# Feed-forward pipeline: three counts moved to ScalarE, the low part of x and the flag's matmul moved in their slots, the spare output bank from tile 10 on

### What is the reference?

```python
def ffn(x):                       # x: 2048 x 512
    z = x @ ternary(W_syn).T + b_syn            # 2048 x 2048
    thresh = top_k(z, 204)[..., -1:]            # per token
    hidden = where(z >= thresh, relu(z), 0)
    out = hidden @ ternary(W_out).T + b_out
    return layernorm(x + out, gamma, beta)

x = x + 0.5 * ffn(layernorm(x))
x = x + attention(layernorm(x))   # 16 heads of 32, causal, scores in full precision
x = x + 0.5 * ffn(layernorm(x))
```

### What was edited?

Four things, in both passes. The table of counts on VectorE loses slot 4's one, one of slot 5's two and slot 7's; ScalarE makes them. VectorE's order in a slot begins with the update, and up to slot 8 the low part of x comes right behind it, ahead of the counts, the ternary weights and the selection. TensorE's matmul over the flags goes behind `mm1`'s chunk 3 in slots 7 and 8, where it was behind chunk 2. The output of the even tiles 10, 12 and 14 goes to the free bank of z, in place of that of the odd tiles 11, 13 and 15, so that tile 10 waits for tile 8's residual and not for tile 9's.

```diff
-        ON_DVE = {4: (1,), 5: (1, 3), 6: (1, 3), 7: (3,)}
+        ON_DVE = {5: (1,), 6: (1, 3)}
...
         def out_bank(i):
 
-            return zP[:, 0:D] if i > LO_FROM and i % 2 else oP[:, :]
+            return zP[:, 0:D] if i >= LO_FROM and i % 2 == 0 else oP[:, :]
...
                     pe.wait_ge(sm["sum_read"], 3)
-                    if i > LO_FROM:
+                    if i >= LO_FROM:
                         pe.wait_ge(sm["z_evac"], 4 * NT * (f + 1))
                         pe.wait_ge(sm["y_set"], g - 1)
                     elif g:
...
                         late_ok = s >= S_OUT + LO_FROM
-                        if c == 2 and not late_ok:
+                        if c == (3 if s in (S_SEL, S_OUT) else 2) and not late_ok:
                             do(ok_rows, f, s, S_SEL)
...
                 for s in slots:
+                    if FIRST_UPD <= s <= LAST_UPD:
+                        update(f, s)
+                    early = s <= S_OUT and (f, s) != (0, 0)
+                    if early:
+                        do(x_lo, f, s, 0)
+                    for k in range(NC):
+                        count_here(f, s, k)
                     if f == 0 and 2 <= s < 6:
                         ternary(1, s - 2)
-                    if FIRST_UPD <= s <= LAST_UPD:
-                        update(f, s)
-                    if s in ON_DVE and s < S_SEL:
-                        for k in range(NC):
-                            count_here(f, s, k)
                     do(h_lo, f, s, S_OUT + 1, 3)
                     do(below, f, s, S_SEL)
                     do(h_lo, f, s, S_OUT, 0)
-                    if (f, s) != (0, 0):
+                    if not early and (f, s) != (0, 0):
                         do(x_lo, f, s, 0)
                     if (f, s) == (0, 1):
                         search_start()
                     do(pick, f, s, S_SEL)
-                    if s in ON_DVE and s >= S_SEL:
-                        for k in range(NC):
-                            count_here(f, s, k)
                     do(h_lo, f, s, S_OUT, 1)
```

### What did one profiled run look like?

How to read it: one execution, slowest core, us unless ns; L and a number is a source line. 1 busy time by engine, 2 the same in 40 slices (tenths; PEclk the granted TensorE clock), 3 DMA queues, 4 the chain that set the end, 5 groups by cost and what they waited for, 6 DMA issues and landing times. The chain is left out here.

```text
span 1262.7 us, 18129 instructions
## 1 busy us (share of the span) xinstructions
PE 1100.0 (87%) x5990; PEld 493.5 (39%) x5990; DVE 908.0 (72%) x2247; ACT 793.0 (63%) x1181; POOL 367.1 (29%) x400
## 2 busy tenths in 40 slices
PE   0777999987869789999999799999799799998886
PEld 0333555544434323232344233322244355554443
DVE  5788788988943787885334887783236888888793
ACT  5468798887623536667614356567235888988762
POOL 2101144444562144100220450002100124443356
PEclk9998899998998889999999899999899999999899
DMA  9200000000010222110000321110000000000000
GB/s 369 82 1 1 2 1 1 2 1 1 1 47 9 51 59 52 48 39 2 1 21 6 77 53 43 35 35 2 1 1 1 1 1 18 18 18 18 18 18 34
DMA packets 22286, 37.44 MB, mean 30 GB/s; under 512 B 5398, under 2 KB 7833, under 8 KB 21532
## 3 DMA queue, kind: packets, MB, share of 16 engines
q1 hardware_dynamic: 21404, 34.54, 8.6%
q0 software_dynamic: 768, 1.57, 0.5%
HBM read 19.17 MB, written 4.21 MB: 19 GB/s over the span
## 5 line engine op out<-in xcount | busy, mean ns | idle before, releaser
L802 ACT ACTIVATE arena<-arena,X 128x2048 int8<-128x2048 f32 x148 | 296.0, 2007 | 8.8 <-DVE X L1228 8.6
L857 ACT ACTIVATE arena<-zP,asc 128x512 f32<-128x512 f32 (+3 forms) x384 | 200.6, 582 | 109.3 <-PE zP L652 78.7
L502 PE MATMUL zP<-T,arena 128*128 128x512 f16 x1024 | 251.7, 390 | 6.7 <-DVE arena L1187 6.7
L554 PE MATMUL oP<-T,arena 128*128 128x512 f16 x832 | 206.2, 393 | 7.5 <-DVE arena L1343 7.5
L758 ACT ACTIVATE arena<-zP,sc 128x512 f32<-128x512 f32 x128 | 87.9, 689 | 107.7 <-PE zP L507 107.7
L502 PEld LDWEIGHTS zP<-T,arena 128*128 128x128 f16 x1024 | 102.5, 101 | 133.4 <-issue 16.7
L554 PEld LDWEIGHTS oP<-T,arena 128*128 128x128 f16 x832 | 83.2, 100 | 89.1 <-issue 18.7
L648 PE MATMUL zP<-arena 98*128 98x512 f16 (+3 forms) x384 | 110.6, 334 | 2.9 <-DMA arena<-arena 1.9
L1468 DVE RECIPROCAL arena<-arena 128x128 f32<-128x128 f32 x64 | 57.1, 927 | 61.7 <-ACT arena L870 61.7
L629 PE MATMUL hP<-arena 96*128 96x512 f16 (+3 forms) x256 | 84.4, 352 | 15.8 <-DVE mx L1446 12.9
L973 POOL TENSOR_SCALAR ln<-ln 128x1 f32<-128x1 f32 x32 | 38.6, 1206 | 202.5 <-DVE ln L1172 202.3
(11 more groups left out here) (196 smaller groups left out, 1876.1 us busy)
## 6 DMA issues: line engine op xcount, KB each, us to landing
arena<-arena SPq DMA_DIRECT2D x168, 64.0 KB, 2.0
arena<-in_w_synT SPq DMA_DIRECT2D x4, 1024.0 KB, 8.2
arena<-in_w_outT SPq DMA_DIRECT2D x4, 1024.0 KB, 14.8
out_dram<-x_sb SPq DMA_DIRECT2D x16, 256.0 KB, 2.0
x_sb<-in_x SPq DMA_DIRECT2D x3, 1024.0 KB, 14.0
arena<-in_w_o SPq DMA_DIRECT2D x2, 1024.0 KB, 5.0
arena<-arena POOLq DMA_DIRECT2D x24, 64.0 KB, 1.9
arena<-in_b_syn SPq DMA_DIRECT2D x1, 1024.0 KB, 11.9
```

The costliest lines, as they stand in the source:

```text
L502: pe.matmul(zP[:, c * CW:(c + 1) * CW], part[:, g % 2, k, :], T1[:, k, c * CW:(c + 1) * CW], start=(n == 0 and k == 0), stop=False)
L554: mm = pe.matmul(o, part[:, k, :], T2[:, k, :], start=(c == 0 and n == 0 and k == 0), stop=False)
L802: act.activation(junk[:, counted[0] % 2, :], Z[:, g % ZR, :], ACT.Sign, bias=X[:, 2, k:k + 1], accum_out=S[:, k:k + 1]).then_inc(sm["cnt"], 1)
L857: act.activation(PT[:, m // 4 % 2, h, q0:512], colP[m % 3][:, q0:512], ACT.Exp, scale=asc[:, g, 10:11]).then_inc(sm["exp_done"], 1)
```

### How fast was the old version?

| | before |
|---|---|
| device time, median of 3 (lowest to highest) | 1262.74 us (1262.4 to 1263.25) |
| the profiled execution's own time | 1264.52 us |
| its span in the profile | 1262.7 us |
| TensorE (PE) busy | 1100.0 us, 87% |
| VectorE (DVE) busy | 908.0 us, 72% |
| ScalarE (ACT) busy | 793.0 us, 63% |
| GpSimd (POOL) busy | 367.1 us, 29% |
| granted TensorE clock, mean | 0.956 |

### Faster or slower?

New time over old: 0.9868, so faster.

| | before | changed |
|---|---|---|
| device time, median | 1262.99 us (1262.4 to 1265.44, 4 runs) | 1246.26 us (1245.3 to 1249.55, 4 runs) |
| ratio of the runs, 95% interval | | 0.9868 (0.9845 to 0.9892) |
| the profiled execution's own time | 1264.52 us | 1247.17 us |
| its span | 1262.7 us | 1245.4 us |
| TensorE / VectorE / ScalarE busy | 1100.0 / 908.0 / 793.0 us | 1089.0 / 893.8 / 804.1 us |

The kernel is 16.7 us faster (1262.99 - 1246.26), and the two profiles differ by 17.3 us. The page of the changed kernel shows what moved: VectorE does 14.2 us less and ScalarE 11.1 us more. TensorE has the same matmuls; 49 records of them are missing from this trace (5941 against 5990), so its 11.0 us less can't be read as saved work.

What follows compares the result with a forecast made beforehand. VectorE was taken to pace the filling slots, VectorE and ScalarE to limit the drain. Savings of 7 + 2.5 + 5 + 8 = 22.5 us of 1262.7, shaded to 21, gave 1242 us, range 1235 to 1251 us.

Steps and rivals of the forecast that it cites:

- VectorE sets the pace of the filling slots: First pass, tile 4's turn to tile 8's: 50.4 us for four slots holding about 8.7 us of TensorE work each.
- The counts' size: Three counts per pass leave VectorE: 7 us saved in the first pass's filling, 2.5 us in the second's slot 7.
- ScalarE's third count in slot 4: First pass, slot 4: gives back about 0.8 us of the 7.8 us taken from VectorE, so 7 us stay.
- the strongest case against the change: ScalarE's late counts hold up each update: six add 12 us, later flags 2.6 us, against 13 us saved: 1264 us.
- The spare bank: Slot 18: removes TensorE's 3.50 us wait for tile 9's bank and VectorE's 3.97 us flag wait; 4 us each pass.
- The flag's matmul: Slots 7 and 8: of TensorE's 3.38 us stall in slot 8, 2.5 us is saved, twice, 5 us; slot 7's isn't added.
- the giveback: After slot 8's stall: the flag is read about 1 us later and the next tile's cut with it.

### Why was the prediction right, and where its sum was too large?

The forecast was 1242 us, in a range of 1235 to 1251 us, from a sum of 22.5 us less a little. Measured was 1246.26 us, 16.7 us less than before. The main cause is two of the four parts: three counts fewer on VectorE in each pass, and the spare output bank for tile 10. Alone on the old kernel these two gave 11.9 us of the 15.7 us that the whole change gave beside them (1250.21 and 1246.41 us against 1262.11 us).

Slot n is the time from tile n's turn of x on TensorE to the next tile's. The time before the drain can be split in two: the slots that hold the counts that were moved, and slots 8 and 9, which hold the flag's stall and what it does to the next slot. All are in us, from one trace for each kernel.

| kernel | slots 4 to 7, pass 1 | slots 6 and 7, pass 2 | slots 8 and 9, pass 1 | slots 8 and 9, pass 2 |
|---|---|---|---|---|
| before | 50.36 | 25.22 | 37.61 | 36.19 |
| counts and bank alone | 44.33 | 23.26 | 34.50 | 37.56 |
| these and VectorE's new order | 46.10 | 24.18 | 36.01 | 34.49 |
| changed (the flag's place too) | 45.54 | 23.98 | 34.83 | 34.66 |
| changed, profiled again | 45.77 | 23.97 | 35.02 | 34.62 |

- **VectorE sets the pace of the filling slots: right.** The claim was that TensorE's 4.95 us wait was due to VectorE's work and not to its order. With the counts alone put back on VectorE the kernel took 1256.65 us, and its two fillings were 5.4 and 3.4 us longer than the changed kernel's. With the low part of x alone put back behind VectorE's counts it took 1246.94 us, no different from the changed kernel. TensorE's wait had moved: 4.18 us for the next tile's turn of x in the changed kernel, 4.01 us for the low part with that put back. So taking work off VectorE shortened these slots, and moving one operation forward did not. The Trainium skill (Perfetto Trace Analysis, Optimization Strategy) says that the most contended engine can change from one regime of a kernel to the next, and advises to look, within a regime, for the gaps of the engine in question and for what blocks it. Here the regime of the filling is VectorE's, and the profile's 87% for TensorE against 72% doesn't tell it.

- **The counts' size, 7 us in pass 1 and 2.5 us in pass 2, 9.5 us together: a little high.** With the counts and the bank alone the slots that hold the moved counts were 6.0 and 2.0 us shorter than before, 8.0 us. The forecast let ScalarE's third count in slot 4 give back 0.8 us; in the changed kernel's pass 1 VectorE's update in slot 5 waited 1.49 us for ScalarE. That was the only update of the filling that waited, so the strongest case against the change, counts on ScalarE that hold up every update, did not come about.

- **VectorE's new order, put at nothing in the sum: by the traces it cost about 2 us.** Against counts and bank alone, the changed kernel's slots 4 to 7 took 1.2 us more in pass 1 and its slots 6 and 7 took 0.7 us more in pass 2 (45.54 against 44.33, 23.98 against 23.26). The kernel that differs from counts and bank alone by the order and nothing else took 1.8 and 0.9 us more in them. In pass 2 it is the early low part of x: with that alone put back these slots took 23.27 us. What it is in pass 1 no run separates, since the update at the head of the slot was never put back alone.

- **The spare bank, 4 us a pass, 8 us: right in cause, a little high in size.** With the old banks put back the kernel took 1255.34 us, and slot 18 was 3.5 and 3.3 us longer, 6.8 us. Between the traces of before and after the slot lost 3.5 and 3.8 us. The wait for tile 9's residual was ahead of the flag's matmul in TensorE's order, so VectorE stood as well (3.97 us). The later slots kept their length (from tile 11's cut to tile 12's 13.97 us in pass 2 before, 13.98 us after), so the gain reached the end.

- **The flag's matmul, 2.5 us a pass, 5 us: by the traces half of that.** The forecast took the 3.38 us that TensorE stood in slot 8 as a loss, less about 1 us for the later flag. With the new place the stall is gone, but VectorE waits 1.22 us for the flag's sum, cuts the tile later and makes the low part of h later, for which TensorE waits 1.12 us at the end of slot 8. Slot 9 then takes 18.46 us, with two more short waits of TensorE (0.30 us before the flag's matmul, 0.45 us for the residual); with the old place it takes 17.25 us. In all traces slots 8 and 9 together took 34.7 us on average with the new place (ten passes in five traces) and 36.1 us with the old one (six passes in three traces), 1.3 us a pass. In the passes whose slot 8 ran at a granted clock of 1.00 it was 33.3 and 33.9 us with the new place and 34.5 us twice with the old one. So the giveback, which the forecast put at about 1 us, took most of the 3.38 us.

- **The clock falls with either place, and only sometimes.** In the kernel with the counts and the bank alone, waits of 3.37 and 3.59 us came in the same slot of the two passes. After the first TensorE went on at a granted clock of 1.00 and the slot took 17.25 us; after the second it ran 3.3 us at 0.50, the 1.2 GHz level, and the slot took 20.31 us. In the kernel of before slot 8 took 20.36 and 18.94 us. In the changed kernel, after waits of 2.61 and 0.73 us at the end of slot 7 of pass 1, slot 8 began with about 3 us at 0.50. The Trainium skill (TensorE: Matmul & The Clock Gate, HAM oscillation — how this bites in real kernels) says that a long enough wait for data between two bursts of matmuls puts the array back to the low clock, in which the next burst begins. The traces agree with that for the 3.59 us wait, and show beside it that of three waits of 3.37 us one was followed by the low clock and two were not.

- **What stays open.** In the traces the difference of 17.7 us is 8.0 for the counts, 1.9 lost by the new order, 7.3 for the bank and 4.3 in slots 8 and 9, of which about 2.7 is the flag's place by the averages above; the rest goes with a low clock in slot 8 of the kernel of before (0.83 and 0.91). The timed runs divide it in another way. The counts and the bank together gave 0.98%, 12.4 us, against the 17.5 us of the forecast and the 17.1 us that one trace of them shows in the fillings and slot 18. Putting the flag's place back cost 6.3 us by the changed kernel's first ratio (0.9918 against 0.9868) and 4.7 us by its second (0.9881), about the 5 us of the forecast. By the same two ratios the counts put back cost 9.1 or 7.5 us, and the banks 8.6 or 7.0. With 6.3 us for the flag the single parts add up to more than the whole, so these differences carry an error of some microseconds. Both ways agree that the counts and the bank are the larger part and that the new order gave nothing; whether the sum was too large at the counts and the bank or at the flag's place is not settled.

### What carries over to other kernels?

When one engine's total work fills a slot, moving an operation to the front of its order moves the other engine's wait and can lengthen the slot; take work off that engine, and time the new order by itself. A wait costs most where it stands in front of something a third engine needs: look at what is queued behind it. A later signal pays back in the next stage what its stage gains, so add up both slots before counting a stall as a gain.

### What did the runs show of the hardware that was not expected?

TensorE idled 3.37 us in slot 8 of pass 1 and ran on at 1.00, idled 3.37 us in the same slot of another kernel's pass 1 and came back at 0.62 over the next 4 us, and after 3.59 us at 0.50. All three had a busy stretch at 1.00 ahead of the wait (TensorE busy 4.00 of 4.00 us, 4.54 of 4.60 us and 4.70 of 4.70 us). The clock also fell with shorter waits: in slot 7 of the changed kernel's pass 1 TensorE idled 2.61 us, worked 0.66 us, idled 0.73 us, and then ran 2 us at 0.50 and the next at 0.60. And the middle of the program, which the change leaves as it is, took between 557.09 and 562.28 us in the eight traces, 559.67 and 557.09 us in two executions of one kernel.
